# A post-norm transformer layer on eight cores: the second half's feed-forward in token halves, with its residuals added by TensorE

**Trace summary.** How to read it: one execution, slowest core, us unless ns; L and a number is a source line. 1 busy time by engine, 2 the same in 40 slices (tenths; PEclk the granted TensorE clock), 3 DMA queues, 4 the chain that set the end, 5 groups by cost and what they waited for, 6 DMA issues and landing times.

```text
span 204.5 us, 3675 instructions; the slowest of 8 cores (198.6 to 204.5 us)
## 1 busy us (share of the span) xinstructions
PE 175.9 (86%) x1391; PEld 74.3 (36%) x1391; DVE 143.7 (70%) x228; ACT 105.7 (52%) x216; POOL 72.8 (36%) x106
## 2 busy tenths in 40 slices
PE   7996999879719888999789999999999998869970
PEld 2341374444402323244223442333323324644650
DVE  3657472899937999999999969888553034875663
ACT  2025222473801928484657977598679684026600
POOL 7500333333421233211671147406573132214631
PEclk9998899999985999999999999999999999999998
DMA  6831395365980000300000000000000000001102
GB/s 167 221 125 25 129 325 185 111 175 163 231 134 4 2 3 0 104 3 0 0 6 0 0 3 0 2 5 0 0 5 0 0 0 3 0 0 53 38 16 103
DMA packets 8241, 11.96 MB, mean 59 GB/s; under 512 B 800, under 2 KB 5664, under 8 KB 8096
## 3 DMA queue, kind: packets, MB, share of 16 engines
q1 hardware_dynamic: 7792, 10.55, 16.7%
q0 software_dynamic: 432, 1.18, 3.7%
HBM read 8.65 MB, written 4.19 MB: 63 GB/s over the span
## 4 chain that ended last, share of the span: by engine, by line
PE 53%; DVE 22%; DMA 8%; issue 7%; ACT 4%; SPq 2%; POOL 1%; POOLq 0%; DVEq 0%
DVE row_max L894 12%; PE ps L1212 11%; PE ps L1258 11%; PE ps L1061 7%; PE ps L1141 6%; PE ps L1190 6%; DMA stack<-qk_rows 5%; DMA x_t<-in_x_t 3%; PE ps L1271 3%; ACT probs L751 3%; PE ps L1226 2%; PE ps L1106 2%; DVE stats L950 2%; PE ps L1147 2%; PE ps L1113 2%
## 5 line engine op out<-in xcount | busy, mean ns | idle before, releaser
L894 DVE TENSOR_REDUCE row_max<-ps 128x2 f32<-128x1024 f32 (+1 forms) x64 | 71.6, 1153 | 19.2 <-PE ps L1147 12.3
L751 ACT ACTIVATE probs<-ps 128x512 f32<-128x512 f32 (+1 forms) x128 | 64.1, 575 | 23.2 <-PE ps L1190 22.5
L1212 PE MATMUL ps<-probs,v_ones 128*32 128x512 f32 (+3 forms) x384 | 42.3, 515 | 0.4 <-DVE o_turned L927 0.2
L1141 PE MATMUL ps<-stack 64*128 64x512 f16 (+3 forms) x192 | 33.4, 338 | 10.0 <-DMA stack<-qk_rows 4.9
L619 POOL TENSOR_SCALAR_AFFINE_SELECT probs<-probs 128x512 f32<-128x512 f32 x32 | 20.4, 638 | 39.2 <-ACT probs L751 19.7
L1190 PE MATMUL ps<-stack 64*128 64x512 f16 (+1 forms) x128 | 31.1, 373 | 2.8 <-ACT probs L751 2.0
L747 ACT ACTIVATE probs<-ps 128x512 f32<-128x512 f32 (+1 forms) x32 | 14.0, 488 | 19.4 <-PE ps L1183 19.1
L1141 PEld LDWEIGHTS ps<-stack 64*128 64x128 f16 x192 | 9.8, 94 | 37.7 <-DVE row_max L894 19.1
L1190 PEld LDWEIGHTS ps<-stack 64*128 64x128 f16 x128 | 8.6, 94 | 24.1 <-ACT probs L751 19.3
L1147 PE MATMUL ps<-above_parts,ident_parts 64*128 64x128 bf16 x256 | 17.1, 216 | 0.0
L1061 PE MATMUL ps<-x_t,wqkv 128*128 128x512 f32 x32 | 16.6, 654 | 0.2 <-DMA x_t<-in_x_t 0.2
(11 more groups left out here) (108 smaller groups left out, 214.8 us busy)
## 6 DMA issues: line engine op xcount, KB each, us to landing
stack<-qk_rows SPq DMA_DIRECT2D x12, 256.0 KB, 3.6
qk_rows<-parts SPq DMA_DIRECT2D x9, 256.0 KB
x_rows<-in_x_rows SPq DMA_DIRECT2D x1, 1024.0 KB, 8.5
out_x<-x_t SPq DMA_DIRECT2D x4, 256.0 KB, 2.5
qk_rows<-spare_rows SPq DMA_DIRECT2D x3, 256.0 KB
wqkv<-in_w_qkv SPq DMA_DIRECT2D x1, 512.0 KB, 4.2
x_t<-in_x_t SPq DMA_DIRECT2D x1, 512.0 KB, 5.9
x_t<-in_x_t SPq DMA_DIRECT2D x2, 256.0 KB, 7.1
```

Of the source, the lines that this page charges most:

```text
L751: act.activation(tile[:, j, 0:w], ps[:, 4 + use % BANKS, 0:w], ACT.Exp, scale=scale_of_exp).then_inc(exp_done, 1)
L894: dve.tensor_reduce(maxima[:, half, :, p, qt % TILES], banks[:, :, 0:w], AX.X, ALU.max).then_inc(free_of(step), 2)
L1141: last_of_bank.append(pe.matmul(ps[:, pair_bank(step, i), c0:c0 + w], stack[g][rows, c, Q, p, tile_cols(qt % TILES)], stack[g][rows, half, ...
L1212: last = pe.matmul(ps[32 * j:32 * j + 32, O_BANK, c0:c0 + w * P], v_ones[:, kt, g * HG + j, :], probs[slot_count[n, s] % RING][:, j, 0:w * ...
```

**Timings so far.**

| Quantity | before |
|---|---|
| median of 3 runs | 207.81 us |
| time of the profiled execution | 206.21 us |
| span of its slowest core (core 2) | 204.5 us |
| spans of the 8 cores | 198.6 to 204.5 us |
| TensorE matmuls busy | 175.9 us (86%) |
| VectorE busy | 143.7 us (70%) |
| ScalarE busy | 105.7 us (52%) |
| GpSimd busy | 72.8 us (36%) |
| mean granted TensorE clock, core 2 | 0.971 |

**Computes.**

```python
def _layernorm(x, axis=-1, eps=1e-05):
    m = jnp.mean(x, axis=axis, keepdims=True)
    v = jnp.var(x, axis=axis, keepdims=True)
    return (x - m) / jnp.sqrt(v + eps)

# x (8, 1024, 256) f32, 16 heads of 16, hidden 768, w_* integers of -127 to 127
def attention(x, W_qkv, W_proj):
    q, k, v = split(x @ W_qkv.T)            # each (8, 16, 1024, 16)
    scores = jnp.einsum('bhqd,bhkd->bhqk', q, k) / math.sqrt(16)
    scores = jnp.where(jnp.tril(ones(1024, 1024)), scores, -jnp.inf)
    out = jnp.einsum('bhqk,bhkd->bhqd', softmax(scores), v)
    return merge_heads(out) @ W_proj.T

def ffn(x, w_gate, w_up, w_down):           # weights times 1/127
    return (silu(x @ wg.T) * (x @ wu.T)) @ wd.T

x = _layernorm(x + attention(x, W_qkv, W_proj))
x = _layernorm(x + ffn(x, w_gate, w_up, w_down))
```

**Modification.** In the second half of the tokens the gate and up products of one hidden slice and one block of 256 tokens now share one bank, and silu, product and split work on that block. The residual of both norms is added in PSUM by TensorE (an identity times x; an identity scaled by 127/2 times x1), the statistics are taken from PSUM, and VectorE writes the normalized rows from there. The hidden rows of the second half get buffers of their own, in the memory of `parts`. After the last scores, the banks that the scores used serve as a third pair. The position of the load of the feed-forward weights goes from 0.78 to 4.3, and all other positions of the order have new values.

```diff
-SCALE_ON_DVE = {('l1', 1, 0), ('l1', 1, 1), ('l2', 0, 0), ('l2', 0, 1), ('l2', 1, 0), ('l2', 1, 1)}
+SCALE_ON_DVE = {('l1', 1, 0), ('l1', 1, 1)}
 PARTS_ON_POOL = {(1, 0), (1, 1)}
-DIVIDE_ON_POOL = {0, 1, 2, 3, 4, 6}
+DIVIDE_ON_POOL = {0, 1, 2, 3, 4, 5, 7}
 HIDDEN_ON_POOL = {0, 1, 2, 3}
 WARM_UP = 19
 PV_LAG = 2
-PAIRED = {0, 3, 6, 7}
+PAIRED = {0, 1, 2, 4, 6, 7}
 NARROW = 2
...
+QK_FIRST = [(-15.534, -15.166), (-14.606, -11.593)]
+PARTS = [((-9.363, -5.047), (-6.94, -6.837)), ((-5.424, -2.706), (-3.35, -0.342))]
+V_FIRST = [-3.246, -2.157]
+CHOSEN = [((-5.99, -5.603), (-5.216, -5.194)), ((-5.298, -4.211), (-4.148, -3.67))]
+LOAD_FIRST = [-1.746, -6.624]
+QK_SECOND = [(-5.272, -2.945), (-1.859, -1.2)]
+V_SECOND = [-0.654, -0.196, -0.022, 3.637]
+LOAD_FFN = [4.3]
+LOAD_SECOND = [-0.235, 1.945, 3.624, 1.136]
+PROJECT_FIRST = [(4.192, 4.271), (8.027, 8.027)]
+PROJECT = [(4.263, 4.343), (8.03, 8.056)]
+NORM_1 = [(4.177, 5.412), (8.212, 8.354)]
+TURN_X1 = [(5.223, 5.236), (8.504, 8.549)]
+GATES = [(5.393, 5.408), (5.448, 5.583), (6.124, 6.208), (6.158, 6.45), (6.473, 6.762), (6.69, 7.118)]
+HIDDEN = [-0.004, -0.087, 0, -0.004, 0.196, 0]
+GATE_HALVES = [(8.77, 8.812, 9.049, 9.079, 9.124, 9.32), (9.34, 9.516, 9.801, 9.808, 9.888, 9.913)]
+HIDDEN_HALVES = [(0.158, 0.168, 0.101, 0.155, 0.198, 0.019), (0, 0.13, 0, 0.087, 1.037, 1.157)]
+RESIDUAL = [8.63, 8.711]
+DOWNS = [((7.104, 7.552), (8.048, 8.513)), ((9.621, 9.686), (10.309, 12.79))]
+NORM_2 = [(7.978, 8.799), (10.827, 13.876)]
...
+    for b in range(2):
+        place([(853, ("dx", 1, b))], (RESIDUAL[b], RESIDUAL[b]))
+        for hc in range(hc_count):
+            at = GATE_HALVES[b][hc]
+            place([(853, ("gw", 1, b, hc))], (at, at))
+            place([(1, ("hw", 1, b, hc))], (at + HIDDEN_HALVES[b][hc], at + HIDDEN_HALVES[b][hc]))
...
+                if k > last_scores and not early_pairs:
+                    early_pairs, free[2] = count[2], pe + 1500
+                pair = min(range(2 if scored and k < last_scores else 3), key=lambda i: free[i])
...
+        spare_parts = all_parts[:].rearrange("p a b t -> p (a b t)")
+        h_hi_second, h_lo_second = (spare_parts[:, i * HC * CH:(i + 1) * HC * CH].rearrange("p (h t) -> p h t", t=CH)
+                                    for i in range(2))
+        scaled_ident = sb("scaled_ident", [P, P], F32)
...
             engine.wait_ge(rstd_done, ln_count[kind, c, b] + 1)
-            ln, buf, done = (2 * c, x1[c], x1_ready[c][b]) if kind == "l1" else (2 * c + 1, z_sb[c], out_ready[c][b])
+            ln, buf, done = (2 * c, x1[c], x1_ready[b]) if kind == "l1" else (2 * c + 1, z_sb[c], out_ready[c][b])
+            if c:
+                step = ("pj" if kind == "l1" else "dn", c)
+                for t in (2 * b, 2 * b + 1):
+                    last = engine.tensor_scalar(buf[:, t, :], tile_of(step, t), mean_var[:, ln, t, 0:1], rstd[:, ln, t:t + 1],
+                                                ALU.subtract, ALU.mult)
+                last.then_inc(free_of(step) if kind == "l1" else done, 1)
+                return
...
+            def split_half(c, b, hc):
+                k, done = unit_count[c, b, hc], second_hidden[c, b, hc]
+                cols = slice(b * CH // 2, (b + 1) * CH // 2)
+                pool.wait_ge(h_hi_second_done, done + 1)
+                pool.tensor_tensor(h_lo_second[:, hc, cols], h_sb[k % 3][:, 0:CH // 2], h_hi_second[:, hc, cols],
+                                   ALU.subtract).then_inc(h_split, 1)
...
+            def gate_half(step):
+                k = unit_count[step[1:]]
+                wait_ready(act, step, step[3] % 2)
+                wait_for_gate_act(k)
+                act.activation(gate_act[k % 2][:, 0:CH // 2], ps[:, pair_bank(step, step[3] % 2), 0:CH // 2], ACT.Silu,
+                               scale=W_SCALE).then_inc(gate_done, 1)
...
-            def hidden_high(c, hc):
-                k = split_count[c, hc]
-                wait_read(act, ("gu", c, hc))
-                if hc == 0:
-                    wait_read(act, ("dn", c - 1))
-                act.copy(h_hi[:, hc, :], h_sb[k % 3][:]).then_inc(h_hi_done, 1)
+            def hidden_high(c, b, hc):
+                k = unit_count[c, b, hc]
+                wait_read(act, ("hw", c, b, hc), hc % 2)
+                if second_hidden[c, b, hc] == 0:
+                    for stored in STORED:
+                        act.wait_ge(qk_stored[stored[0]][stored[1]], 16 * len(PAIRS))
+                act.copy(h_hi_second[:, hc, b * CH // 2:(b + 1) * CH // 2], h_sb[k % 3][:, 0:CH // 2]
+                         ).then_inc(h_hi_second_done, 1)
...
+            dve.tensor_scalar(scaled_ident[:], ident[:], 1.0 / FFN_SCALE, None, ALU.mult).then_inc(scaled_ident_set, 1)
...
-            def ln_statistics(ln, b, count, buf):
+            def ln_statistics(ln, b, count, rows_of_tile, eps=EPS):
                 tiles = (2 * b, 2 * b + 1)
                 for t in tiles:
-                    last = dve.bn_stats(stats[:, ln, t, :], buf[:, t, :])
+                    last = dve.bn_stats(stats[:, ln, t, :], rows_of_tile(t))
...
                 if (c, b) == (0, 0):
                     dve.wait_ge(rows_loaded, 16)
                 wait_ready(dve, step, b)
+                if c:
+                    ln_statistics(2 * c, b, ln_count["l1", c, b], lambda t: tile_of(step, t))
+                    return
                 dve.tensor_tensor(two_tiles(x1[c], b), ps[:, pair_bank(step, b), :],
                                   two_tiles(x_rows[:, c * TILES:(c + 1) * TILES, :], b), ALU.add).then_inc(free_of(step), 1)
                 wait_read(dve, step, b)
-                ln_statistics(2 * c, b, ln_count["l1", c, b], x1[c])
+                ln_statistics(2 * c, b, ln_count["l1", c, b], lambda t: x1[c][:, t, :])
             def x1_low(c, b):
...
+            def hidden_half(c, b, hc):
+                k, step = unit_count[c, b, hc], ("hw", c, b, hc)
+                dve.wait_ge(gate_done, k + 1)
+                if k >= 3:
+                    dve.wait_ge(h_split, k - 2)
+                dve.scalar_tensor_tensor(out=h_sb[k % 3][:, 0:CH // 2], in0=ps[:, pair_bank(step, hc % 2), CH // 2:CH],
+                                         scalar=0.5 * W_SCALE, in1=gate_act[k % 2][:, 0:CH // 2], op0=ALU.mult,
+                                         op1=ALU.mult).then_inc(free_of(step), 1)
...
             def add_ffn(c, b):
                 step = ("dn", c)
                 wait_ready(dve, step, b)
+                if c:
+                    ln_statistics(2 * c + 1, b, ln_count["l2", c, b], lambda t: tile_of(step, t), EPS / FFN_SCALE ** 2)
+                    return
                 dve.scalar_tensor_tensor(out=two_tiles(z_sb[c], b), in0=ps[:, pair_bank(step, b), :],
-                                         scalar=2.0 * W_SCALE, in1=two_tiles(x1[c], b), op0=ALU.mult,
+                                         scalar=FFN_SCALE, in1=two_tiles(x1[c], b), op0=ALU.mult,
                                          op1=ALU.add).then_inc(free_of(step), 1)
                 wait_read(dve, step, b)
-                ln_statistics(2 * c + 1, b, ln_count["l2", c, b], z_sb[c])
...
+                if c and kc == 0:
+                    if b == 0:
+                        pe.wait_ge(rows_loaded, 16)
+                    for t in (2 * b, 2 * b + 1):
+                        pe.matmul(tile_of(step, t), ident[:], x_rows[:, c * TILES + t, :], start=t % 2 == 0, stop=False,
+                                  skip_group_check=True)
                 for t in (2 * b, 2 * b + 1):
                     last = pe.matmul(ps[:, pair_bank(step, b), (t % 2) * D:(t % 2 + 1) * D], a_t[c][:, kc, tile_cols(t)],
-                                     wproj[:, kc, :], start=kc == 0 and t % 2 == 0, stop=kc == KC - 1, skip_group_check=True)
+                                     wproj[:, kc, :], start=c == 0 and kc == 0 and t % 2 == 0, stop=kc == KC - 1,
+                                     skip_group_check=True)
                 if kc == KC - 1:
                     last.then_inc(ready_of(step), 1)
...
             def turn_x1(c, b):
                 step = ("x1", c)
-                pe.wait_ge(x1_ready[c][b], 1)
+                if c:
+                    wait_read(pe, ("pj", c), b)
+                else:
+                    pe.wait_ge(x1_ready[b], 1)
...
+            def gate_and_up(c, b, hc):
+                step = ("gw", c, b, hc)
+                bank = pair_bank(step, hc % 2)
+                if hc % 2 == 0:
+                    wait_free(pe, step)
+                for part in (x1_hi[c], x1_lo[c]):
+                    if hc == 0 and part is x1_hi[c]:
+                        pe.wait_ge(x1_hi_done, 2 * c + b + 1)
+                    elif hc == 0:
+                        wait_read(pe, ("x1", c), b)
+                    for w, weights in enumerate((wgate, wup)):
+                        for kc in range(KC):
```

(134 more changed lines are left out.)

11 lines of the change are left out of this document (2 added, 9 removed).

**Effect.** The kernel takes 199.77 us after the change, the median of 4 runs (199.04 to 201.47), against 207.8 us before. All ratios leave out executions in which the cores of a die ran at a lower granted clock; the medians of times keep them, which matters for one of them, the 208.3 us of the kernel before beside three of the runs (207.4 us without them).

What follows compares the result with a forecast made beforehand. TensorE was taken as the limit from the last attention values on. The second half's 0 to 1 us and 1.8 us for the attention's new order summed to about -2.5 us: 205.3 us, between 202.0 and 208.8 us.

Steps and rivals of the forecast that it cites:

- the new order of the attention: Attention, where TensorE idles 4.67 us between 60 and 100 us: better order and less clock dip give 1 to 2 us, taken as 1.8 us.
- The second half's end: Second half of the tokens, from the last attention values on: the change there alone is worth 0 to 1 us.
- The mechanism: From the last attention values on: added TensorE residual work fills 3.3 us of gaps; TensorE ends 0.7 us later at worst.
- the forecast 4.0 us: Projection and feed-forward: four f32 residual products of 128x256 each add about 4.0 us of TensorE work.
- eight passes: TensorE's residual work: eight recorded passes, equal to four f32 products, took 1.99 us, the basis for its added cost.
- The forecast 0.7 us: Behind TensorE's end: the addition of 0.70 us in front of the last statistics goes, worth 0.7 us.
- The other side, about 211 us: Projection residual products delay the projection, PSUM reads and half-width instructions starve TensorE, 4.0 us unhidden; slower by over 2%: 0.10.

**Why the forecast missed.**

**The cause of the gain.** In the kernel before, three loads of feed-forward weights (1.18 MB together) were issued at about 50 us, right behind four loads of queries and keys into `stack`, which TensorE needed at 55 us. The slowest of the four then took 6.8 to 10.6 us to land, by core. With the weights moved to about 91 us and nothing else changed, the same four loads took at most 5.0 us, and the kernel took 202.49 us instead of 208.3 us (207.4 us without the slow executions), ratio 0.9785, where the whole change reached 0.9627. The early load had cost in two ways: TensorE stood for up to 5.5 us until `stack` had landed, and on core 2 it then ran at a granted clock of 0.50, and the stretch around its wait of 4.92 us was 5.37 us longer than with the late load. The metric is the slowest core, and this wait differed by core; so the worst of eight counted. The change ends the collision twice, as its new order also issues only two of the four stack loads ahead of the weights.

**The step that failed.** The forecast put 1.8 us on everything ahead of the second half's feed-forward and called it the new order of the attention. It read a window from 60 to 100 us, with 4.67 us of idle TensorE and a clock of 0.92, as stalls that a better order and a clock dip less might partly fill. It didn't ask what ended the idle time, and its sum has no term for the moved weight load. The window also began too late: the wait runs from about 55 to 60 us. What stands there is a DMA wait of 4.92 us, with 10.0 us for a transfer whose median is 3.6 us, followed by a low clock. The term had the right sign and the wrong cause, and was too small: with the weight load moved alone the kernel was 2.15% faster, about 4.5 us, and with the whole new order, the load included, and the old end 2.5%, about 5.2 us (201.49 us).

**The order of the attention apart from the load.** With the load already late, the rest of the new order took the kernel from 202.49 to 201.49 us. A difference of 1.0 us (0.35% by the ratios) is within the noise of the times, but the traces show it. VectorE turns the attention result once in each of eight rounds. From the first to the last of these turns every core took 107.5 instead of 110.1 us, and about 1 us of this was given back by a later first turn (54.75 to 57.28 us, against 53.96 to 56.41 us), a mark that differs by over 2 us between the cores.

**The second half's end, forecast at 0 to 1 us.** The size came out a little above that. With the new feed-forward of the second half and its norms alone, the kernel took 206.22 us against 206.81 us, ratio 0.9943, about 1.2 us by the ratio. The mechanism was as forecast: TensorE's residual products, 3.65 us of the chain instead of the forecast 4.0 us, filled idle time that fell from 3.16 to 0.30 us. The stretch from the last attention values to the last product stayed at 27 us, and behind it 6.6 us became 6.0 us. The forecast priced eight passes by their busy time, 1.99 us; on the chain, from their start to the start of the next product, eight passes took 1.73 us. The forecast 0.7 us for the addition that goes in front of the last statistics is close too: from the last turn to VectorE's last write all cores took 29.07 or 29.08 us, instead of 29.91 or 29.92 us.

**The other side, about 211 us.** The forecast's way to a loss was that the residual products of the projection stand between the last attention values and the statistics, and that nothing of their cost hides. They do stand there, but nearly all of it hid: TensorE was busy 2.96 us longer in that stretch, and its idle time was 2.86 us shorter.

**What the parts add up to.** By the ratios the late load gives 2.15%, the rest of the new order 0.35%, the new end alone 0.57%. That is 3.07% of the 3.73% measured. In place of the old end in the new order, the new end took the kernel from 201.49 to 199.77 us, 1.2% by the ratios, more than alone. A part of this the traces show: from the last turn to VectorE's last write the old end took 30.15 to 30.17 us in the new order instead of 29.92 us, while the new end took 29.07 to 29.09 us in every kernel that has it. Another part lies behind that write: up to the end of the span all cores took 3.3 to 3.7 us in the kernel before, but seven cores 3.8 to 4.3 us with the old end in both kernels with the late load. Why is open. The intervals of the ratios are as wide as the remainder.

**The two cures overlap.** In the changed kernel with the early weight load put back the time was 200.92 us, only 1.2 us worse, ratio 0.9713 to the kernel before. The new order issues two stack loads instead of four just ahead of the weights. With these positions alone the kernel before took 204.25 us, ratio 0.9881. So the late load was worth 0.9% when it was taken out of the whole change, and 2.15% when it was made alone: how much is put down to it depends on whether the other cure is there.

The Trainium skill bears on this in "DMA: Bandwidth & Descriptors", section "Queues, rings and completion order": each DMA engine takes turns, packet by packet, between the queues that have work. The traces don't show the turns, but they fit: SyncE's and GpSimd's loads were issued on different queues, and both kinds landed later when they were under way together. On core 7 the slowest stack load took 10.6 instead of 5.0 us and the last weight load 11.5 instead of 7.7 us. A queue of its own didn't shield the urgent transfer.

**What to carry to other kernels.**

A prefetch that has tens of microseconds to spare still has a price if it is issued together with a transfer that is needed at once: look for a transfer whose time to landing is a multiple of its median, and what else was issued in the microseconds around it. When a diff moves many numbers, cost the moved transfers first and each on its own, and read the releaser of every idle time before calling it a matter of order. On several cores compare the same stretch on all of them: stretches that agree to 0.03 us and one that differs by 4 us tell where to look.

**What was not expected of the hardware.**

- The same program with the same transfers waited very differently on the eight cores: 11.44 to 15.53 us for one stretch in the kernel before, from the first to the second turn of the attention result, and 10.15 to 10.16 us with the weight load moved. All later stretches up to the last turn agreed to within 0.05 us in both.
- A 4 KB transfer was late too: `stack<-max_rows`, the row maxima, made TensorE wait 2.19 us on the slowest core with the weights early in the changed kernel, and at most 2.84 us (core 4) in the kernel before.
- In the window from 58 to 61 us, core 2 of the kernel before used 0.92 of its DMA engines' time for 137 GB/s, while 50 to 55 us gave 258 GB/s at a share of 0.99. Full engines did not mean full throughput.
